# Unused TensorE products in the prologue of an eight-core attention kernel: more in each gap, and four ahead of all

### What does this kernel compute?

```
def _L0_xattn_ref(x, context, w_qkv, b_qkv, w_ckv, b_ckv, g1, be1, g2, be2, gf, bf, w1, b1, w2, b2):
    qkv = (_ln(x, g1, be1) @ w_qkv + b_qkv).reshape(b, t, 3, h, dh)
    q, k_self, v_self = (qkv[:, :, 0], qkv[:, :, 1], qkv[:, :, 2])
    ckv = (context @ w_ckv + b_ckv).reshape(b, s, 2, h, dh)
    ...
    scores = jnp.einsum('bthd,bshd->bhts', q, k) * scale
    attn = jax.nn.softmax(jnp.where(mask, scores, -jnp.inf), axis=-1)
    attn_out = jnp.einsum('bhts,bshd->bthd', attn, v).reshape(b, t, d)
    x = x + attn_out
    hdn = jax.nn.gelu(_ln(_ln(x, g2, be2), gf, bf) @ w1 + b1, approximate=False)
    return x + (hdn @ w2 + b2)

x = _L0_xattn_ref(x, ctx, ...)    # causal over the tokens, all of the context
x = _L1_xattn_ref(x, ctx, ...)    # self attention, cross attention, gated feed-forward
x = _L2_xattn_ref(x, ctx, ...)    # two one-head attentions, two gelu layers
x = _L3_xattn_ref(x, ctx, ...)    # one-head attention
```

### What does the change do?

Gaps of TensorE that end before 12.0 planned us (7.0 before) are all filled. Up to 8.0 planned us a gap of over 0.1 us gets products for (room + 0.4) / 2, and from 8.0 to 12.0 us for room + 0.4, in place of room / 2 - 0.05 before 7 us and of at most 0.85 * (room - 0.05) behind it. Ahead of its first wait on the identities TensorE makes four more products of 256 bf16 columns into bank A, from a stretch of the buffer `late` (which the kernel uses only much later) that VectorE sets to 1.0 with its first instruction. The order of the jobs and their banks stay.

```
 LAST_DENSITY = 0.62
-ALL_FILLED_UNTIL = 7.0
+ALL_FILLED_UNTIL = 12.0
+COLD_UNTIL = 8.0
+FIRST_FILL = 4
...
             room = start - since
             if start < ALL_FILLED_UNTIL:
-                room = room / 2 - 0.05
+                room = (room + 0.4) / (2 if start < COLD_UNTIL else 1) if room > 0.1 else 0.0
             elif room > 0.12:
                 room = 0.85 * (room - 0.05)
             if room > 0.1:
...
+        first_fill = sem("first_fill")
...
         @block.tensor
         def _(pe):
+            pe.wait_ge(first_fill, 1)
+            ones = late[:, 0, 0:3 * P // 2].bitcast(BF16)
+            for _ in range(FIRST_FILL):
+                pe.matmul(bank("A")[:, 0:2 * P], ones[:, 0:P], ones[:, P:3 * P], start=True, stop=True)
             pe.wait_ge(consts, 5)
             for job in ORDER["PE"]:
                 pe_job(pe, job)
...
         @block.vector
         def _(dve):
+            dve.memset(late[:, 0, 0:3 * P // 2], 1.0).then_inc(first_fill, 1)
             dve.memset(st[:, :, 6:8], 0.0).then_inc(eps_set, 1)
             dve.memset(st[:, :, 8:9], D * EPS).then_inc(eps_set, 1)
```

### What did one profiled run look like?

One profiled execution on the slowest core, in us unless ns is written; L12 is line 12 of the kernel. 1 busy time (PEld: TensorE's weight loads), 2 busy tenths in 40 slices (PEclk: granted clock), 3 DMA queues, 4 the chain that ended last, 5 costly groups with the idle time before them and its releaser, 6 DMA issues.

```text
span 258.8 us, 6792 instructions; the slowest of 8 cores (257.4 to 258.8 us)
## 1 busy us (share of the span) xinstructions
PE 240.7 (93%) x2329; PEld 158.3 (61%) x2329; DVE 182.8 (71%) x505; ACT 161.7 (62%) x297; POOL 66.5 (26%) x197
## 2 busy tenths in 40 slices
PE   4898999999999897899999999999999999997976
PEld 2595767665647646665665454455466569866754
DVE  7648888889965339898888998947456456637562
ACT  2562594665857846577988768586776846351553
POOL 4129432212221304231332121113303212014230
PEclk9999999999999999999999999999999999999999
DMA  4693047200000000000300000220000000000000
GB/s 134 148 299 111 3 133 152 39 3 0 3 4 0 3 0 3 0 3 1 104 22 3 0 3 0 63 62 5 3 0 3 3 0 3 0 0 4 1 3 20
DMA packets 9767, 8.64 MB, mean 33 GB/s; under 512 B 2189, under 2 KB 9351, under 8 KB 9607
## 3 DMA queue, kind: packets, MB, share of 16 engines
q1 hardware_dynamic: 9111, 7.66, 11.2%
q10 hardware_dynamic: 624, 0.54, 0.7%
HBM read 6.26 MB, written 1.94 MB: 32 GB/s over the span
## 4 chain that ended last, share of the span: by engine, by line
PE 75%; DVE 14%; ACT 5%; issue 4%; POOL 1%; DVEq 0%; POOLq 0%; ACTq 0%
PE psum L1147 13%; PE psum L1116 11%; PE psum L1044 7%; PE psum L1079 6%; DVE mx L1642 5%; PE psum L1168 3%; PE psum L1143 3%; PE psum L996 3%; PE psum L1071 3%; PE psum L1185 3%; PE psum L1288 3%; PE psum L1095 3%; PE psum L1075 2%; PE psum L1011 2%; PE psum L1194 1%
## 5 line engine op out<-in xcount | busy, mean ns | idle before, releaser
L1642 DVE TENSOR_REDUCE mx<-psum 128x1 f32<-128x512 f32 (+5 forms) x176 | 94.7, 584 | 20.0 <-PE psum L1071 7.2
L1476 ACT ACTIVATE E<-psum 128x1024 f32<-128x1024 f32 (+1 forms) x72 | 68.6, 977 | 20.9 <-PE psum L1116 15.1
L1116 PE MATMUL psum<-q_stack,k_stack 100*128 100x256 bf16 (+1 forms) x224 | 34.5, 265 | 0.8 <-ACT q_stack L1464 0.7
L1147 PE MATMUL psum<-E,v_self 128*9 128x256 f32 (+1 forms) x448 | 32.9, 366 | 0.1
L1943 POOL TENSOR_TENSOR rs<-mv,nhalf 128x1 f32<-128x1 f32 x34 | 18.9, 560 | 40.5 <-DVE mv L1602 40.3
L1079 PE MATMUL psum<-k_stack,q_stack 100*128 100x512 bf16 (+3 forms) x96 | 28.3, 327 | 0.7
L1961 POOL TENSOR_SCALAR nm<-mx 128x8 bf16<-128x8 f32 x28 | 6.9, 246 | 77.4 <-DVE mx L1642 61.0
L1116 PEld LDWEIGHTS psum<-q_stack,k_stack 100*128 100x128 bf16 x224 | 20.9, 97 | 7.5 <-issue 1.7
L1464 ACT COPY q_stack<-psum 4x512 bf16<-4x512 bf16 x28 | 16.0, 571 | 13.0 <-PE psum L1095 12.7
L1248 PE MATMUL psum<-identb 128*128 128x256 bf16 x112 | 17.6, 293 | 2.0 <-POOL nhalf L1987 2.0
L1079 PEld LDWEIGHTS psum<-k_stack,q_stack 100*128 100x128 bf16 x96 | 9.2, 97 | 13.1 <-issue 9.7
(11 more groups left out here) (220 smaller groups left out, 463.9 us busy)
## 6 DMA issues: line engine op xcount, KB each, us to landing
wset<-in_weights SPq DMA_DIRECT2D x1, 1664.0 KB, 14.4
q_stack<-q_scratch SPq DMA_DIRECT2D x6, 192.0 KB, 3.4
bc<-in_bc SPq DMA_DIRECT2D x1, 960.0 KB, 9.7
wset<-in_weights SPq DMA_DIRECT2D x1, 832.0 KB, 6.2
q_scratch<-parts SPq DMA_DIRECT2D x3, 192.0 KB, 2.2
q_scratch<-parts SPq DMA_DIRECT2D x3, 128.0 KB, 1.7
k_stack<-k_scratch SPq DMA_DIRECT2D x2, 192.0 KB, 4.8
x<-in_x SPq DMA_DIRECT2D x2, 128.0 KB, 3.6
```

The lines of the kernel that those rows point to most:

```text
L1116: mm = pe.matmul(ps[:, j * HT:j * HT + HT - q0], k, q, start=True, stop=not masked)
L1147: mm = pe.matmul(o, v, e[:, j, 0:HT - q0], start=first, stop=last, tile_position=(0, KB * j), skip_group_check=True)
L1476: r = act.activation(e[:, :, 0:m], ps.rearrange("p (j t) -> p j t", j=4)[:, :, 0:m], ACT.Exp)
L1642: dve.tensor_reduce(o, src, AX.X, ALU.max).then_inc(frees(job), 1)
```

### What were the times without the change?

| | before |
|---|---|
| device time, median of 3 runs | 260.7 us (260.57 to 261.45) |
| the profiled execution's own time | 260.61 us |
| its span, slowest core (core 2) | 258.8 us |
| spans of all cores | 257.4 to 258.8 us |
| TensorE busy | 240.7 us (93%) |
| VectorE busy | 182.8 us (71%) |
| ScalarE busy | 161.7 us (62%) |
| GpSimd busy | 66.5 us (26%) |
| unused products, L1248 | 112 |
| chain of waits: TensorE, VectorE, ScalarE | 75%, 14%, 5% |

### What was predicted before the run?

The prologue's chain, mostly TensorE at its lower clock level on the slowest core, was taken as the bound; -1.3 - 1.0 - 0.2 + 0.2 + 0.5 = -1.8 us gave 258.9 us, range 257.7 to 260.8 us.

### Faster or slower?

New time over old: 0.9964, so close to no change.

| | before | after |
|---|---|---|
| device time, median of 20 runs | 260.68 us | 260.02 us |
| ratio after / before | | 0.9964 (95%: 0.9952 to 0.9976) |
| profiled execution's own time | 260.61 us | 259.85 us |
| its slowest span | 258.8 us (core 2) | 258.1 us (core 3) |
| its spans of all cores | 257.4 to 258.8 us | 256.6 to 258.1 us |

A forecast was written before the change was run, and what follows sets the result against it.

The forecast's parts named there:

- Step 1: Prologue, 18 products laying out k: every core at the upper clock level, removing the 1.3 us between cores.
- Step 2: Prologue: level up before 8 us, so four projection products halve (1.0 us less) and transposes give about 0.2 us.
- Step 3: Prologue costs: VectorE memset about 0.2 us, fillers overrunning gaps before the 18 products and the projections, together about 0.5 us.

### Why was the prediction right in direction and nearly three times too large?

**What caused the gain.** The slowest of eight cores sets the time, and before the change that was a core whose TensorE was still at its lower clock level (0.21 us for 256 columns, that is 1.2 GHz) when it came to the 18 products that lay out k and the context's k by heads: 3.54 us, against 1.88 us on a core at the upper level. After the change those 18 take 1.87 us on every core, the first scores of the slowest core start at 18.62 us instead of 19.30, and the device time goes from 260.68 to 260.02 us (ratio 0.9964). What had held these cores down was the 1.00 us of idle ahead of the 18: with 13 products added in that gap alone, every core of the profile had them at 1.87 us. (Other cores had the same idle and were at the upper level behind it; which ones changes from run to run.) Yet that alone brought nothing (260.84 us), as the added products themselves ran at the lower level on such a core and put the 18 off by 1.4 us; and the four products ahead of all alone brought nothing either (260.91 us). The new fillers in all gaps without these four took the ratio to 0.9976 (0.9963 to 0.9989), the whole change to 0.9964.

**Step 1, the 1.3 us between the cores are won: held in effect.** On the slowest core the 18 products are no longer at the lower level. (Early and late cores still lie 1.3 to 1.5 us apart, since the early ones gained by step 2.) The step named the right rows: the same group at two durations on two cores of one profile.

**Step 2, every core is up before 8 us, so the four projection products halve (1.0 us) and the transposes give 0.2: this failed on the core that counts.** In the profile after, five cores had risen by 6.3 us and had the projections at 1.10 us; on cores 1, 3 and 7 they took 1.89 to 1.92 us, only 0.12 to 0.15 us less than before. These three end at 258.0 and 258.1 us, the others at 256.6 to 257.3. Over 20 runs 49 of 160 spans were at 257.8 us or more, so that the chance of eight cores without one is (111/160)^8, 5%, if cores are late independently of each other; it was one run of the 20. The prediction went by what most cores would do, where the metric asks for the worst of eight.

**Why they are late.** At the lower level the nine products ahead of the first transpose end 0.41 us before it. The filler rule had asked for a count that should cover a gap at 0.21 us a product, but up to the plan's start of that transpose, 4.87 us, where the real one is at 6.34. With 11 products there instead of nine all eight cores rose by 7.4 us, the projections took 1.10 us on all, one of 48 spans was at 257.8 us or more, and the time fell to 259.37 us, ratio 0.9937 (0.9916 to 0.9959). With the 11 products but without the four ahead of all it was 259.42 us, ratio 0.9934. The interval still touches that of the change (0.9952 to 0.9976), the counts of late spans are far apart. So some 0.65 us of the 1.1 us that were missing are shown: they went to an idle of 0.41 us. Once it is closed, the four products on ones change nothing that the intervals, 0.2% either way, could show. The latest first scores came even 1.03 us earlier (17.59 against 18.62 us), but not all of that reached the end: with the 11 products six of eight cores idle 0.26 to 0.76 us on TensorE at 43 to 44 us, ahead of the scores of the second block, and the longest core (257.6 us) is one of them, while the latest one of the prologue does not idle there and takes 257.0 us. What they wait for, most likely the load of `k_stack`, was not tested. So part of what a faster prologue gives can be lost to waits behind it, which the prediction did not have. The Trainium skill, "TensorE: Matmul & The Clock Gate", Part 1, "What's actually happening", says that the hardware judges TensorE's activity in a window that runs on freely and is not set back when a kernel starts, so that the point of the rise moves from run to run. The traces agree: eight cores of the changed kernel that all start TensorE at 1.12 us rise at different points, and which cores are the late ones changes from run to run.

**Step 3, the costs: right in sum by luck, wrong in place.** The memset took 0.22 us on VectorE and put the first transpose off by 0.16 us (6.18 to 6.34); 0.2 had been said. The overrun of the fillers had been put at 0.5 us ahead of the projections and the 18 products. Measured on the slowest core, by when the last input was there, it is 0.11 us ahead of the projections (ScalarE's copy of the transpose ends at 8.17 us, an early core goes on 0.25 us behind it, this one at 8.53 us), 0.12 us ahead of the 18 (VectorE's last part of k begins at 11.71 us, before the change the 18 followed 0.68 us behind that, here they begin at 12.51 us), and 0.38 us ahead of the v projection behind them, a gap that the prediction had not looked at. There VectorE's second copy of `k_stack` ends at 14.90 us, in the kernel before TensorE went on 0.14 us behind that copy, and here eleven products hold it until 15.42 us. In all 0.61 us, of which the prediction's own two places had 0.23. With four fewer products there and one fewer ahead of the 18, the way from the first of the 18 to the v projection fell from 2.91 to 2.53 us; the time, 260.11 us (ratio 0.9963, 0.9946 to 0.9979), did not show it.

**The sum as measured.** On the slowest core: -1.26 us (first scores of a late and an early core before, 19.30 and 18.04) - 0.12 + 0.16 + 0.61 = -0.61 us, against 0.68 us in the traces (19.30 to 18.62 us) and 0.66 us between the medians. (The two differ by 0.07 us, which the late core gains behind the v projection.) The term that was mis-sized is that of step 2, 1.2 us said and 0.1 measured. The range of 257.7 to 260.8 us held the time; the point of 258.9 us, a sum of full gains on all eight cores, did not.

### What carries over to other kernels?

When a kernel runs on many cores and its time is that of the slowest, read the same group of products on every core: where it takes nearly twice as long on one core as on another (here 3.54 against 1.88 us), look for the clock level first; the worst core is what you pay for. Unused products that are to raise the level should leave no pause (here 0.41 us of one kept three cores of eight low), so count them at the lower level's price and up to the measured start of the next job, not the planned one; behind the rise the same count is an overrun on the chain. Here a gap closed late in the prologue cost what it saved (260.84 us, ratio 1.0000), as on late cores its products ran at the lower level; closing the first gap paid (259.37 us, ratio 0.9937). Then look for the next point at which cores part, as a load further on can take back part of the gain.

### What did the runs show of the hardware?

- The granted clock read 1.00 in all of the stretch in which core 2 of the kernel before needed 3.54 us for 18 products (12.30 to 15.50 us). On core 5 of the run with the four products alone, where the level had once risen and fallen, the same 18 products took the same 3.54 us and the granted clock read 0.54. So in these profiles the granted clock showed the lower level only behind a first change, and in the prologue only the durations showed it.
- A level that has risen can fall again within a few microseconds: three unused products at 7.06 us took 0.49 us on that core, and the two context projections at 9.37 us took 0.72 us, as on cores that had not risen. Ahead of the fall lay idles of 1.27 us ahead of the first transpose and 0.42 us ahead of the projections.
- 15 unused products took 1.80 us at the upper level, (1.80 - 0.27) / 14 = 0.109 us from start to start, and seven at the lower one 1.69 us, (1.69 - 0.42) / 6 = 0.21 us. The Trainium skill, "TensorE: Matmul & The Clock Gate", Part 1, "Wait — 56ns, not 53.3ns?", gives the distance of two starts as columns over 1.2 GHz at the lower level, and as columns over 2.4 GHz and about 2.5 ns more at the upper one, by which 256 columns are, as an estimate, 0.213 and 0.109 us. The traces agree.
